# Decoder layer on one core: orders of copies on ScalarE and VectorE, and the place of four weight splits on GpSimd

### What does this kernel compute?

```python
def reference(x, ctx, w_qkv, w_o, alpha, beta, W1, b1, W2, b2, Wr, br):
    x = x + attention(layernorm(x), w_qkv, w_o)      # softmax(q k^T / 8) v, 16 heads, then w_o
    n = layernorm(x)
    sim = sigmoid(beta + alpha * einsum('bkd,btd->bkt', ctx, n))
    mask = one_hot(argmax(sim, axis=1))              # each token chooses one context row
    rows = (einsum('bkt,btd->bkd', sim * mask, n) + ctx) / (mask.sum(-1) + 1)
    x = x + n + einsum('bkt,bkd->btd', sim, rows)
    f = layernorm(x)
    weights = softmax(top-2 of (f @ Wr + br))
    h = gelu(f @ W1[e] + b1[e])                      # for each of the 8 experts, exact gelu
    return x + sum_e weights[e] * (h @ W2[e] + b2[e])
```

### What was edited?

Four things move and nothing is added but one wait. On ScalarE, the copy of batch 1's turned tokens in round 1 (`copy_xaT(1)`) goes ahead of the third unit's exponentials. On VectorE, in rounds 1 to 5, the copy of a projection (`copy_qk(s + 2)`) goes ahead of the third reciprocal; and `add_normalised(0)` goes from the end of round 6 to a place between the last two reciprocals of round 7. On GpSimd, `split_second(1)` goes from round 4 to the stretch behind the rounds, where it stands with `split_second(2)` ahead of `root(4)`; the splits 3, 4 and 5 stand behind a wait until VectorE has written the fifth layer norm.

```diff
@@ GpSimd
                 if k == 4:
                     split_second(0)
                     root(2)
-                    split_second(1)
...
                 if k == 7:
                     root(3)
+            split_second(1)
+            split_second(2)
             root(4)
-            for m in range(2, 5):
+
+            pool.wait_ge(norm_ready, QT * 5)
+            for m in range(3, len(SPLIT)):
                 split_second(m)
             offset_exponential(2)
             offset_exponential(3)
...
             sigmoid(3)
-            split_second(5)
             root(5)
@@ ScalarE
                 if k == 0:
                     copy_v(1)
+                if k == 1:
+                    copy_xaT(1)
                 if k == 5:
                     copy_x2nT(0)
                 exponentials(u + 2)
-                if k == 1:
-                    copy_xaT(1)
                 exponentials(u + 3)
@@ VectorE
                 elif k < 6:
                     copy_two(s - 2)
-                if k in (0, 6):
+                if k == 5:
+                    rest_x2(0)
+                if k < 7:
                     copy_qk(s + 2)
                 if k >= 6:
                     copy_two(s - 2)
-                if k == 5:
-                    rest_x2(0)
                 reciprocal(u + 2)
-                if 0 < k < 6:
-                    copy_qk(s + 2)
+                if k == 7:
+                    add_normalised(0)
                 reciprocal(u + 3)
...
                 if k == 6:
-                    add_normalised(0)
                     context_rows(0)
```

### Where does the old version spend its time?

The page is one execution under the profiler, slowest core; times in us unless marked ns, Lnnn a source line. Parts: engine busy times, 40 slices in busy tenths (PEclk is TensorE's granted clock), DMA queues, the critical chain, the costliest instruction groups (busy, mean ns, idle before and its releaser), DMA issues.

```text
span 152.0 us, 3239 instructions
## 1 busy us (share of the span) xinstructions
PE 146.7 (97%) x1109; PEld 124.9 (82%) x1109; DVE 101.2 (67%) x265; ACT 86.1 (57%) x247; POOL 87.5 (58%) x141
## 2 busy tenths in 40 slices
PE   6999999999999999999999999999999999999993
PEld 6775857759567896696978979999999999999992
DVE  0568996785965659889597457858444666647823
ACT  3129675575836626798469609568833554446440
POOL 1445989699595964859737402946740115547730
PEclk9999999999999999999999999999999999999999
DMA  4999350399000000000000000000000000430001
GB/s 120 231 262 343 86 140 3 75 288 312 26 0 0 4 0 0 0 0 6 0 0 0 4 0 2 0 4 0 0 4 0 0 0 5 130 112 2 4 0 37
DMA packets 15952, 8.37 MB, mean 55 GB/s; under 512 B 7312, under 2 KB 14656, under 8 KB 15936
## 3 DMA queue, kind: packets, MB, share of 16 engines
q1 hardware_dynamic: 15664, 8.04, 19.8%
q10 hardware_dynamic: 272, 0.13, 0.3%
HBM read 7.89 MB, written 0.27 MB: 54 GB/s over the span
## 4 chain that ended last, share of the span: by engine, by line
PE 67%; DVE 15%; ACT 8%; POOL 3%; issue 3%; DMA 2%; POOLq 0%
PE bank L848 12%; ACT probs L481 8%; PE bank L643 6%; PE bank L800 5%; PE bank L666 5%; PE bank L801 5%; PE bank L802 5%; PE bank L696 5%; PE bank L680 4%; PE bank L657 3%; DVE nmax L994 3%; DVE xn L978 3%; POOL probs L338 2%; PE bank L748 2%; PE bank L819 2%
## 5 line engine op out<-in xcount | busy, mean ns | idle before, releaser
L338 POOL TENSOR_SCALAR probs<-probs,rden 128x256 f32<-128x256 f32 x64 | 29.4, 479 | 15.3 <-DVE rden L999 15.3
L481 ACT ACTIVATE probs<-bank,nmax 128x256 f32<-128x256 f32 x64 | 29.4, 483 | 12.6 <-DVE nmax L994 12.6
L531 ACT ACTIVATE hid<-bank,b1s 128x256 f32<-128x256 f32 x64 | 25.1, 478 | 17.0 <-PE bank L802 17.0
L489 ACT ACTIVATE probsT<-bank 128x512 f32<-128x512 f32 x32 | 16.6, 599 | 13.4 <-PE bank L666 13.4
L994 DVE TENSOR_REDUCE nmax<-bank 128x2 f32<-128x512 f32 x32 | 20.3, 679 | 1.2 <-PE bank L657 1.2
L848 PE MATMUL bank<-w,hid 128*128 128x128 f32 x160 | 19.6, 275 | 0.0
L800 PE MATMUL bank<-xThi,w1hi 128*128 128x256 f32 x64 | 19.0, 296 | 0.0
L848 PEld LDWEIGHTS bank<-w,hid 128*128 128x128 f32 x160 | 18.7, 192 | 0.1
L801 PE MATMUL bank<-xTlo,w1hi 128*128 128x256 f32 x64 | 17.8, 279 | 0.0
L802 PE MATMUL bank<-xThi,w1lo 128*128 128x256 f32 x64 | 17.8, 279 | 0.0
L643 PE MATMUL bank<-xaT,wqkv 128*128 128x256 f32 x64 | 16.9, 389 | 0.3 <-DVE qk L985 0.3
(11 more groups left out here) (123 smaller groups left out, 282.6 us busy)
## 6 DMA issues: line engine op xcount, KB each, us to landing
w1raw<-L_ffn_W SPq DMA_DIRECT2D x8, 256.0 KB, 3.8
w<-L_ffn_W SPq DMA_DIRECT2D x8, 256.0 KB, 4.8
wqkv<-L_attn_w_qkv SPq DMA_DIRECT2D x4, 256.0 KB, 4.5
wqkv<-L_attn_w_qkv SPq DMA_DIRECT2D x4, 128.0 KB, 3.7
ctx_sb<-ctx SPq DMA_DIRECT2D x1, 512.0 KB, 4.8
wo<-L_attn_w_o SPq DMA_DIRECT2D x1, 512.0 KB, 5.8
probsT<-rows SPq DMA_DIRECT2D x1, 384.0 KB, 4.2
probsT<-rows SPq DMA_DIRECT2D x1, 256.0 KB, 3.7
```

The lines of the kernel that those rows point to most:

```text
L338: last = nc.gpsimd.tensor_scalar(probs[:, u % NP, t], probs[:, u % NP, t], rden[:, u, t:t + 1], 1.0, ALU.mult, ALU.mult)
L481: last = nc.scalar.activation(probs[:, u % NP, t], unit_bank(u)[:, t * S:(t + 1) * S], ACT.Exp, bias=nmax[:, u, t:t + 1], accum_out=den[:, ...
L531: last = nc.scalar.activation(hid[:, p % NHID, i], bank_hidden[p % 4][:, i * S:(i + 1) * S], ACT.Gelu, bias=b1s[:, c:c + 1])
```

### What were the times without the change?

| | before |
|---|---|
| time of the profiled execution | 153.79 us |
| its span in the profile | 152.0 us |
| TensorE matmul busy | 146.7 us (97%) |
| TensorE weight load busy | 124.9 us (82%) |
| VectorE busy | 101.2 us (67%) |
| ScalarE busy | 86.1 us (57%) |
| GpSimd busy | 87.5 us (58%) |
| mean granted TensorE clock | 0.999 of full |

### What was predicted before the run?

The prediction took TensorE to bound the kernel, its matmul queue busy for 97% of the span. Closed waits and a new stall summed as -1.1 + 1.2, about no change: 154.0 us, range 153.3 to 154.7.

### Did it help?

Change in run time: +0.23%.

The changed kernel takes 154.17 us (median of 22 runs, 153.91 to 154.68), the kernel before 153.91 us (22 runs, 153.53 to 154.42). The ratio is 1.0023, 95% interval 1.0014 to 1.0031: a small loss, since the interval lies above 1, and inside the 0.3% that was called no change.

A forecast was written before the change was run, and what follows sets the result against it.

The forecast's parts named there:

- the 0.3% that was called no change: Whole kernel: a time within 0.3% of the kernel before, chance 0.53; faster by more 0.23, slower by more 0.24.
- TensorE bounds the kernel: Whole kernel: TensorE's matmul queue is busy for 97% of the span; only what shortens or creates its stalls counts.
- nothing of a new stall is given back behind it: Behind the turning after round 7: TensorE is busy without a gap to the end and gives none of the stall back.
- four waits of TensorE: Attention rounds: the waits that the change removes, together about 1.1 to 1.2 us if each goes whole.
- 0.3 us for the copy of batch 1's turned tokens: Batch 1's first value projection waits 0.3 us for ScalarE's copy of the turned tokens; the change removes this.
- 0.3 for two copies of projections: Two projections wait 0.3 us together for VectorE's copies; the change removes this.
- most of 0.4 for the similarity: Similarity waits 0.4 us for its tokens; without round 4's split, round 5's exponentials start some 0.7 us sooner, ending most.
- 0.34 for the last probabilities of round 7: Round 7: the last turned probabilities wait 0.34 us for GpSimd; moving VectorE's 0.9 us addition ends that.
- a stall of 1.2 to 1.4 us: Behind round 7: splits 1 and 2 run beside the layer norm, 1.96 instead of 0.60 us, stalling TensorE 1.2 to 1.4.
- the pieces end when the split's second half does: Round 4: two layer-norm pieces take 1.96 us beside a weight split and end with its second half.
- -1.1 + 1.2: Whole kernel: waits removed against the new stall added, about no change, 154.0 us.
- The way to slower that the prediction named: Waits of the rounds close only by half while the new stall lands whole, giving 154.6 us.

### Why was the prediction right?

**The main cause.** The change closes nearly all the waits that TensorE had in the attention rounds, worth about 0.86 us, and opens one that costs 1.17 us. The new one comes from a weight split (a cast of 0.61 us, then a subtraction of 1.27) that GpSimd now starts the moment it has finished the root for the layer norm behind the last round, so that it runs beside that layer norm on VectorE: the layer norm took 1.96 us instead of 0.60. With that split and the next held back until the layer norm was written, and all else as in the change, the kernel took 152.88 us, where the kernel before took 153.78 in the same session and the changed one 154.17 beside 153.91 before. In the same session the kernel before with only GpSimd's part of the change (the moved splits and the wait) took 154.65 us, and with only the moves on ScalarE and VectorE 153.06 us.

**What bounds.** The prediction said that TensorE bounds the kernel and that only its stalls count. That held: the matmul queue is 97% busy before and after, VectorE is even a little less busy after (100.8 instead of 101.2 us), and the time went the other way. The prediction also said that nothing of a new stall is given back behind it. From there to the last expert TensorE took 61.04 us, before 60.99: nothing was.

**What it removes.** The prediction summed four waits of TensorE to 1.1 to 1.2 us "if each goes whole": 0.3 us for the copy of batch 1's turned tokens, 0.3 for two copies of projections, most of 0.4 for the similarity, and 0.34 for the last probabilities of round 7. The first three went, but the worth of all, read from the lengths of the rounds, was 0.86 us: 0.28 in round 1, 0.14 in round 2, 0.30 in round 5 and 0.14 in round 7. This is the term that was too large, by some 0.3 us, and rounds 3 and 7 account for most of it.

In round 3 a projection's wait of 0.16 us for VectorE's copy went and nothing was gained. The next thing that TensorE does there, a value projection, needs the bank that VectorE's copy of the values (line 990) empties. Before:

```profile
42.35 1.10 PE L643 MATMUL bank<-xaT,wqkv 128*128 128x256 f32 x4 [0.16 <-DVE qk L985]
42.43 0.67 DVE L990 COPY v<-bank 128x512 f32<-128x512 f32 x1
43.22 0.30 PEld L625 LDWEIGHTS bank<-wqkv,xaT 128*128 128x128 f32 x2 [0.17 <-issue]
```

After:

```profile
42.02 1.10 PE L645 MATMUL bank<-xaT,wqkv 128*128 128x256 f32 x4
...
42.23 0.67 DVE L992 COPY v<-bank 128x512 f32<-128x512 f32 x1
43.02 0.30 PEld L627 LDWEIGHTS bank<-wqkv,xaT 128*128 128x128 f32 x2 [0.30 <-issue]
```

The projection starts 0.33 us sooner after the change, but the weight load of the value projection only 0.20, and the scores of round 4 are at 46.20 and 46.00 us, as far ahead as round 3 began (36.40 and 36.21). In both kernels that weight load starts 0.12 us behind the end of the copy (43.10 before, 42.90 after). The profile names no releaser for it, but by these times the copy, which stands behind the last reciprocal and its exponentials, came last before the change too, and the wait of 0.16 us ahead of it was free.

In round 7 the prediction had the wait of the weight loads for the normalised probabilities end. It shrank from 0.34 to 0.19 us. Moving the addition out from ahead of the row maxima took 0.90 us off VectorE's list, but the product that followed it now ran beside GpSimd's work and took 0.92 us instead of 0.42; and GpSimd's eight normalisings took 3.84 us instead of 3.66. That is the moved addition's doing: the one normalising that ran beside it took 0.64 us, where the others took 0.48, and with the addition left in its old place the eight took 3.68 us. After, the product, the normalisings, the addition and the wait:

```profile
76.12 0.92 DVE L1059 TENSOR_TENSOR outk<-outk,rcnt 128x256 f32<-128x256 f32 x1
...
79.93 3.84 POOL L338 TENSOR_SCALAR probs<-probs,rden 128x256 f32<-128x256 f32 x8 [3.17 <-DVE rden L1001]
...
81.56 0.49 DVE L1019 TENSOR_TENSOR xr<-xr,xn 128x256 f32<-128x256 f32 x1
...
83.82 0.42 PEld L668 LDWEIGHTS bank<-ident,probs 128*128 128x128 f32 x4 [0.19 <-POOL probs L338]
```

**What it adds.** The prediction took the layer norm's 1.96 us from the end of round 4, where the same split ran beside the two pieces of another layer norm, and expected a stall of 1.2 to 1.4 us. The layer norm took 1.96 us and the stall was 1.17 us. The reason given, that the pieces end when the split's second half does, was tried: with only the cast of 0.61 us beside it and the subtraction held back, the layer norm took 0.86 us and the kernel 152.95 us. The Trainium skill states the mechanism ("SBUF — State Buffer", section "Who interferes with whom"): the two-port forms of VectorE's copies, casts and scalar operations use a second pair of ports that GpSimd needs too, and whichever starts second waits for the other's whole instruction. The traces agree, by the 0.60, 0.86 and 1.96 us of the same layer norm beside nothing, a cast, and a cast with a subtraction; the ports themselves no trace shows.

**The sum.** It was -1.1 + 1.2, and measured -0.86 + 1.17 = +0.31 us, in line with the +0.26 us between the medians. The stall was sized to within 0.03 us and the gains 0.24 too high, so the forecast owes next to nothing to misses that cancel. The way to slower that the prediction named, gains that come only by half under a stall that lands whole, is the direction that the result took: a quarter of the gains failed to come, instead of half.

### What carries over to other kernels?

Judge a move of work to "an idle stretch" of one engine by what its neighbour does there: GpSimd was idle, but VectorE had an operation on the critical path, and the same split that was taken away from one layer norm was put beside another. Look for the collision in the trace of the kernel before, where the same pair may already show its price, and hold the moved work back by one wait on the neighbour's result: that wait turned 0.26 us of loss into 0.9 us of gain. And when several small waits are to close, look for each at what TensorE needs next: where that comes later still, as in round 3, closing the wait gains nothing. What a closed wait gave is read from the length of its stretch.

### What did the runs show of the hardware?

Two GpSimd instructions one after the other did not hold VectorE off as one block: beside a cast that ended at 85.40 us (84.79 + 0.61) and a subtraction from 85.49 to 86.75 us, the first piece of the layer norm was done before 85.66 us, when TensorE turned it, and only the second was held until the subtraction's end, to 86.84 us. A product of two SBUF tensors on VectorE was slowed too (0.92 instead of 0.42 us beside GpSimd's operation on the similarities), and with the splits held back VectorE's cast of 256 columns took 1.20 us beside a subtraction where it took 0.29 us alone. It goes both ways: beside VectorE's addition of two SBUF tensors a normalising on GpSimd took 0.64 us instead of 0.48.
